# Token stage: four rooms for the image rows in place of two

### What does this kernel compute?

```python
def _L0_tok_ref(x, conv_w, conv_b):        # x: (16, 64, 64, 128) f32
    y = lax.conv_general_dilated(x, conv_w, window_strides=(1, 1), padding=[(1, 1), (1, 1)],
                                 dimension_numbers=('NHWC', 'HWIO', 'NHWC'), feature_group_count=C) + conv_b
    y = lax.reduce_window(y, jnp.float32(0.0), lax.add, (1, POOL, POOL, 1), (1, STRIDE, STRIDE, 1), 'VALID') / jnp.float32(POOL * POOL)
    b = y.shape[0]
    ct = y.reshape(b, -1, C)
    return ct
...
h = _L0_tok_ref(x, L0_tok_conv_w, L0_tok_conv_b)
h = jnp.concatenate([h, txt], axis=1)      # txt: (16, 128, 128)
...
```

### What does the change do?

`xin` gets four rooms, each with its own semaphore. Image n goes into room n mod 4, and its load waits for the sums of image n - 4. The other buffers (`inner`, `folded`, `parts`, `txt`, `ptxt`, the windows) keep two slots, and VectorE's wait for its `inner` slot is still for the sums of image n - 2. The stage's share of on-chip memory grows by 32 KB per partition.

```diff
--- before.py
+++ after.py
@@ -484,9 +484,10 @@
             for c, (part_c, dc) in enumerate(((0, 0), (1, 0), (2, 0), (2, -1), (1, 1)))]
     ON_VECTOR = 17
     PAIRS = B // 2
+    ROOMS = 2 * SLOTS
     with ExitStack() as ctx:
         sb, ps, sem = allocators(nc, ctx, "tok")
-        xin = sb("xin", [P, 2, 32, C])
+        xin = sb("xin", [P, ROOMS, 32, C])
         inner = sb("inner", [P, 2, 4, C])
         folded = sb("folded", [P, 2, 4, 3, C])
         tap_diag = sb("tap_diag", [P, len(TAPS) - ON_VECTOR, P])
@@ -496,7 +497,7 @@
         parts = ps("parts", [P, 2, 2, 512])
         ptxt = ps("ptxt", [P, 2, 512])
         pacc = ps("pacc", [P, 2, 512])
-        x_loaded = [sem(f"x_loaded{u}") for u in range(2)]
+        x_loaded = [sem(f"x_loaded{u}") for u in range(ROOMS)]
         txt_loaded = [sem(f"txt_loaded{u}") for u in range(2)]
         inner_ready, parts_done, txt_done, copied, txt_copied, weighted, order, stored = (
             sem(n) for n in ("inner_ready", "parts_done", "txt_done", "copied", "txt_copied", "weighted", "order",
@@ -514,31 +515,33 @@
 
         @block.sync
         def _(sp):
-            with sp.Fori(0, B // 2) as i:
-                for u in range(2):
-
-                    sp.wait_ge(parts_done, 2 * i + u + 1)
-                    sp.dma_start(xin[:, u, :, :].rearrange("p j c -> p (j c)"),
-                                 x_v[bass.ds(2 * i + u, 1)].rearrange("a p f -> (a p) f")).then_inc(x_loaded[u], 16)
-                    sp.wait_ge(txt_done, 2 * i + u + 1)
+            with sp.Fori(0, B // ROOMS) as i:
+                for room in range(ROOMS):
+                    n, u = ROOMS * i + room, room % 2
+
+                    sp.wait_ge(parts_done, n + 1)
+                    sp.dma_start(xin[:, room, :, :].rearrange("p j c -> p (j c)"),
+                                 x_v[bass.ds(n, 1)].rearrange("a p f -> (a p) f")).then_inc(x_loaded[room], 16)
+                    sp.wait_ge(txt_done, n + 1)
                     sp.dma_start(txt[:, u, :],
-                                 R.ins["txt"][bass.ds(2 * i + u, 1)].rearrange("a t c -> (a t) c")).then_inc(
+                                 R.ins["txt"][bass.ds(n, 1)].rearrange("a t c -> (a t) c")).then_inc(
                         txt_loaded[u], 16)
 
         @block.tensor
         def _(pe):
-            pe.sem_inc(parts_done, SLOTS)
+            pe.sem_inc(parts_done, ROOMS)
             pe.sem_inc(txt_done, SLOTS)
             pe.sem_inc(taken, SLOTS)
 
-            def sums(i, u):
+            def sums(i, u, pair):
+                room = 2 * pair + u
                 pe.wait_ge(txt_loaded[u], 16 * i + 16)
                 pe.wait_ge(txt_copied, 2 * i + u + 1)
                 pe.transpose(ptxt[:, u, 0:C], txt[:, u, :], R.c("ident")).then_inc(txt_done, 1)
                 pe.wait_ge(inner_ready, 2 * i + u + 1)
                 pe.wait_ge(copied, 2 * i + u + 1)
                 for jq in range(4):
-                    for part, lhsT in enumerate((inner[:, u, jq, :], xin[:, u, 8 * jq, :], xin[:, u, 8 * jq + 7, :])):
+                    for part, lhsT in enumerate((inner[:, u, jq, :], xin[:, room, 8 * jq, :], xin[:, room, 8 * jq + 7, :])):
                         a = (jq % 2) * 3 * PART + part * PART
                         last = pe.matmul(parts[:, u, jq // 2, a:a + PART], lhsT, R.c("rows"), start=True, stop=True)
                 last.then_inc(parts_done, 1)
@@ -553,17 +556,17 @@
                                      stop=(k == len(TAPS) - ON_VECTOR - 1))
                 last.then_inc(tapped, 1)
 
-            sums(0, 0)
-            sums(0, 1)
+            sums(0, 0, 0)
+            sums(0, 1, 0)
             pe.wait_ge(diag_built, 1)
             with pe.Fori(0, PAIRS // 2 - 1) as i:
                 for pair in range(2):
-                    sums(2 * i + pair + 1, 0)
+                    sums(2 * i + pair + 1, 0, 1 - pair)
                     taps(2 * i + pair, pair)
-                    sums(2 * i + pair + 1, 1)
-            sums(PAIRS - 1, 0)
+                    sums(2 * i + pair + 1, 1, 1 - pair)
+            sums(PAIRS - 1, 0, 1)
             taps(PAIRS - 2, 0)
-            sums(PAIRS - 1, 1)
+            sums(PAIRS - 1, 1, 1)
             taps(PAIRS - 1, 1)
 
         @block.gpsimd
@@ -581,10 +584,10 @@
             def reduce(i, pair):
                 for u in range(2):
                     n = 4 * i + 2 * pair + u
-                    dve.wait_ge(x_loaded[u], 32 * i + 16 * pair + 16)
-
-                    dve.wait_ge(parts_done, n + 1)
-                    v = xin[:, u, :, :].rearrange("p (q r) c -> p q r c", r=8)
+                    dve.wait_ge(x_loaded[2 * pair + u], 16 * i + 16)
+
+                    dve.wait_ge(parts_done, n + 1 + ROOMS - SLOTS)
+                    v = xin[:, 2 * pair + u, :, :].rearrange("p (q r) c -> p q r c", r=8)
                     dve.tensor_tensor(folded[:, u, :, :, :], v[:, :, 1:4, :], v[:, :, 4:7, :], ALU.add).then_inc(
                         half_folded, 1)
                     dve.wait_ge(half_folded, 2 * n + 1)
@@ -639,7 +642,7 @@
                         act.wait_ge(txt_done, 4 * i + 2 * pair + u + 1 + SLOTS)
                         act.copy(R.hT[:, bass.ds(4 * i * T + (2 * pair + u) * T + IMG_TOKENS, TXT_TOKENS)],
                                  ptxt[:, u, 0:C]).then_inc(txt_copied, 1)
-                        act.wait_ge(parts_done, 4 * i + 2 * pair + u + 1 + SLOTS)
+                        act.wait_ge(parts_done, 4 * i + 2 * pair + u + 1 + ROOMS)
                         for bank in range(2):
                             for part in range(3):
                                 src = parts[:, u, bank, 0:6 * PART].rearrange("p (q k) -> p q k", q=2)
```

### Where does the old version spend its time?

The page is one execution under the profiler, slowest core; times in us unless marked ns, Lnnn a source line. Parts: engine busy times, 40 slices in busy tenths (PEclk is TensorE's granted clock), DMA queues, the critical chain, the costliest instruction groups (busy, mean ns, idle before and its releaser), DMA issues. The chain is left out here.

```text
span 3377.8 us, 36616 instructions
## 1 busy us (share of the span) xinstructions
PE 1827.2 (54%) x9065; PEld 1213.6 (36%) x9065; DVE 2037.0 (60%) x5727; ACT 825.0 (24%) x1965; POOL 594.2 (18%) x671
## 2 busy tenths in 40 slices
PE   4757982954339988142762322222323775388760
PEld 4724551632226643041431212212222432266550
DVE  5745752335865652322339999999998136355652
ACT  1143431523003322110431120111212431133220
POOL 0002212031330000325000000000000004752516
PEclk6678996967559998575886666666666887699985
DMA  6535432101046613033118000000000110254432
GB/s 233 209 86 90 103 88 77 37 28 61 19 53 128 131 41 124 12 99 42 54 35 292 0 0 0 0 0 0 0 1 0 38 55 30 80 149 126 131 95 57
DMA packets 287679, 236.92 MB, mean 70 GB/s; under 512 B 71483, under 2 KB 264152, under 8 KB 285198
## 3 DMA queue, kind: packets, MB, share of 16 engines
q1 hardware_dynamic: 234254, 184.06, 18.7%
q10 hardware_dynamic: 39424, 24.41, 3.8%
q0 software_dynamic: 13824, 26.43, 3.1%
HBM read 145.14 MB, written 83.23 MB: 68 GB/s over the span
## 5 line engine op out<-in xcount | busy, mean ns | idle before, releaser
L1109 PE MATMUL a_pO<-a_prob,a_vrow 96*32 96x192 f32 x1024 | 214.6, 333 | 3.6 <-ACT a_prob L1177 3.5
L2076 PE MATMUL f3b_up<-f_w_up,f3b_xt 128*128 x540 | 180.7, 417 | 34.8 <-DVE f3b_xt L2129 27.7
L1218 DVE TENSOR_REDUCE a_peak<-a_pS 96x2 f32<-96x384 f32 x256 | 131.0, 550 | 113.6 <-PE a_pS L1068 60.1
L1177 ACT ACTIVATE a_prob<-a_pT 96x384 f32<-96x384 f32 x256 | 122.5, 486 | 186.0 <-PE a_pT L1098 176.2
L3668 POOL TENSOR_TENSOR hT<-f_y,hT 128x128 f32 (+1 forms) x24 | 10.9, 455 | 815.9 <-ACT f_y L3793 815.9
L2135 DVE TENSOR_TENSOR f3b_hidden<-f3b_up,f3b_first 128x128 f32<-128x128 f32 x270 | 78.7, 291 | 119.1 <-ACT f3b_first L2114 118.2
L2114 ACT ACTIVATE f3b_first<-f3b_up 128x128 f32<-128x128 f32 x270 | 75.0, 278 | 302.7 <-PE f3b_up L2076 298.9
L3820 DVE MATCH_REPLACE8 f_sel_proc<-f_top,f_sel_proc 128x256 f32<-128x256 f32 x360 | 144.8, 410 | 0.0
L3689 PE MATMUL f_turn<-cst,f_sel_proc 128*128 128x128 f32 x48 | 13.4, 434 | 229.6 <-DVE f_sel_proc L3847 229.6
L3813 DVE MAX8 f_top<-f_sel_proc 128x8 f32<-128x256 f32 x360 | 134.1, 415 | 0.0
L3689 PE MATMUL f_turn<-cst,f_sel_in 128*128 128x128 f32 x96 | 23.6, 427 | 197.4 <-DVE f_sel_in L3832 197.4
(11 more groups left out here) (605 smaller groups left out, 5231.5 us busy)
## 6 DMA issues: line engine op xcount, KB each, us to landing
tok_xin<-in_x_dram SPq DMA_DIRECT2D x16, 2048.0 KB
f_xs<-zeros SPq DMA_DIRECT2D x43, 512.0 KB, 4.7
f3b_x<-f_xs SPq DMA_DIRECT2D x270, 64.0 KB
f_ys<-f3b_y SPq DMA_DIRECT2D x270, 64.0 KB
a_qA<-parts ACTq DMA_DIRECT2D x112, 96.0 KB, 3.3
a_kA<-parts ACTq DMA_DIRECT2D x112, 96.0 KB, 3.1
a_final<-scratch SPq DMA_DIRECT2D x80, 96.0 KB, 2.1
scratch<-a_o SPq DMA_DIRECT2D x128, 48.0 KB, 2.7
```

The source lines that it names most:

```text
L1109: last = pe.matmul(to, vrow[:, n % 2, half, h, :], prob[:, h % 2, half, :], start=(half == 0), stop=(half == 1))
L1177: act.activation(prob[:, h % 2, :, :], pT[:, h % 2, 0:2 * T].rearrange("p (a t) -> p a t", a=2), ACT.Exp, scale=scale).then_inc(exp_done, 1)
L1218: dve.tensor_reduce(peak[:, n % 2, :, h], pS[:, h % 2, 0:2 * T].rearrange("p (a t) -> p a t", a=2), AX, ALU.max).then_inc(max_done, 1)
L2076: pe.matmul(up[:, b % 2, 0:2 * F], xt[:, b % 2, :], w_up[:, :, :, :].rearrange("p e k f -> p (e k f)")[:, bass.ds(e * (2 * F), 2 * F)], st ...
```

### What were the times without the change?

| what | value |
|---|---|
| median of 3 runs | 3379.04 us (3371.0 to 3385.19) |
| the profiled execution's own time | 3379.61 us |
| its span | 3377.8 us |
| VectorE busy | 2037.0 us, 60% of the span |
| TensorE matmul busy | 1827.2 us, 54% |
| first of the 16 image loads issued | at 20.73 us |
| last of the 16 image loads issued | at 150.15 us |
| last instruction of VectorE in the token stage starts | at 180.60 us |

### Faster or slower?

Change in run time: -0.69%.

The kernel takes 3356.86 us (median of 14 runs, 3348.51 to 3371.48) against 3381.93 us before (14 runs): a ratio of 0.9931, 95% interval 0.9918 to 0.9944, or 25 us less. The profiled execution has a span of 3351.6 us.

The account below looks back on a forecast made before the run. VectorE was taken to bound the token stage: of 34.2 us of image-load waits, 23 us could go, less 2 us for new TensorE waits, so 21 us off. Predicted 3358 us, range 3349 to 3373.

Parts of the forecast that it names:

- VectorE bounds the stage, and its own work of 15.1 us a pair is the new period: Token stage: VectorE sets the pace; its own 15.1 us a pair becomes the period in place of 17 to 19 us.
- The DMA engines can follow: Token stage loads: at 337 GB/s, a pair's 4.2 MB takes 12.5 us, so DMA keeps up.
- The third image lands about 40 us, the fourth about 46 us, and some 6 us of wait stay in the filling: Start of token stage: third image about 40 us, not 45.13; fourth near 46, still waited for; 23 us can go.
- 2 us are given back to new waits on TensorE: Token stage: TensorE's slack shrinks, so new VectorE waits on it cost 2 us of the saving.
- The text load ahead in the queue holds an image load: Load queue: an image load stays behind a text load awaiting an earlier transpose, so starts only one to two images earlier.
- The strongest rival: Token stage: TensorE takes over at clock 0.50, 17.8 us a pair; kernel about 3382 us; called unlikely, no chance of its own.

### Why was the prediction right, with two terms of its sum off?

The forecast was 21 us less, 3358 us; measured were 25 us less, 3356.86 us. That the time came within 1 us is partly luck: the forecast started from 3379.04 us, the median of the first 3 runs, and over 14 runs the kernel before took 3381.93 us, so the saving was 4 us larger than forecast. **The main cause: each image load is issued earlier, so VectorE, which sets the pace of the token stage, no longer waits for images once the rooms are full.** Its waits for loads fell from 34.2 to 9.4 us, and the last VectorE instruction of the stage moved from 180.60 to 155.78 us, by the same 24.8 us. With four rooms kept but each load held back until the sums of the image two before, the waits were 34.0 us, the stage ended at 180.90 us, and the kernel took 1.0005 times the time before (0.9986 to 1.0025).

- *VectorE bounds the stage, and its own work of 15.1 us a pair is the new period.* Right: 14.7 and 15.0 us in turn. With two more taps a pair on VectorE, 7.4 us of added work, the stage ended 7.2 us later.
- *The DMA engines can follow.* Right. The forecast took 337 GB/s from the stretch of 20.7 to 28.5 us of the kernel before. That stretch holds the start-up of the first load, so it was too low: the first four folds (VectorE's first addition on an image) now start at 28.77, 33.89, 39.12 and 44.24 us, 5.1 to 5.2 us apart, and 2.097 MB in 5.12 us is 410 GB/s. The kernel before had shown this rate already, in the 5.09 us between its first two folds, each of which waited for its load:

```profile
28.54 1.76 DVE L588 TENSOR_TENSOR tok_folded<-tok_xin 128x1536 f32<-128x1536 f32 x1 [3.48 <-DMA tok_xin<-in_x_dram]
...
33.63 1.76 DVE L588 TENSOR_TENSOR tok_folded<-tok_xin 128x1536 f32<-128x1536 f32 x1 [1.88 <-DMA tok_xin<-in_x_dram]
```

- *The third image lands about 40 us, the fourth about 46 us, and some 6 us of wait stay in the filling beyond the first two images.* The sizes were off, for the rate just named: 39.1 and 44.2 us, and 3.9 us of wait. So 2 us more were won there than forecast.
- *2 us are given back to new waits on TensorE.* Mis-sized: nothing was given back. The margin was thin, though. In the pair that VectorE began at 55.82 us, TensorE's taps ran from 64.17 us for 5.54 us, to 69.71 us, and VectorE's addition of them started at 69.82 us. These two terms, 2 + 2 us, make the forecast's 21 us into the 25 us seen.
- *The text load ahead in the queue holds an image load.* Right: in the filling the fourth image's load went out at 30.19 us, just behind a text load that had waited for a transpose, though its room was free, and every later image load left less than 1 us behind a text load too. The loads of the fifth to sixteenth image still went out 14.7 to 18.3 us ahead of their folds. The hold cost nothing: no later fold waited, and from 28.80 us on, while the fourth load was held, the DMA engines were full (row in the last section).
- *The strongest rival: TensorE takes over because its clock falls to 0.50.* It did not come. Its price of 3382 us was also too high by its own terms: with nothing won after the start, the 5 us that the forecast saw won there (the third image at 40 us and not at 45.13 us) would leave about 3374 us. Rows of the kernel after, four stretches of one pair each (length, busy us of TensorE, weight loads, VectorE, ScalarE and GpSimd, granted clock, DMA share, GB/s):

```profile
55.80:70.80 15.00, 12.04 (x53) 11.81 (x54) 13.62 (x24) 3.86 (x18) 0.00 (x0) 0.66 0.63 264
70.80:85.50 14.70, 11.82 (x81) 11.46 (x80) 13.63 (x24) 3.42 (x16) 0.00 (x0) 0.88 0.94 349
85.50:100.50 15.00, 12.04 (x63) 11.82 (x64) 13.63 (x24) 3.85 (x18) 0.00 (x0) 0.66 0.66 248
100.50:115.20 14.70, 12.26 (x57) 11.91 (x56) 13.63 (x24) 3.40 (x16) 0.00 (x0) 0.65 0.69 281
```

The granted clock was 0.65 to 0.88, a mixture of its two levels of 1.2 and 2.4 GHz, where one stretch before had 0.69. That a busier TensorE would keep the clock from falling is not shown: its busy share rose from 0.72 in that stretch to between 0.80 and 0.83, and the clock was lower in three of these four stretches and higher in one. TensorE is busy some 12 us of 15, VectorE 13.6 us in every stretch: it has hardly a gap left. With two taps a pair moved from VectorE to TensorE, VectorE waited for the taps 1.22 and 1.64 us in two pairs, and 4.6 us of 7.4 us were won. So TensorE is the next limit, as the rival said, though without the fall of the clock to 0.50, and the change stopped just short of it.

How deep the loads must run was left open by the forecast. With the four rooms kept and each load issued after the sums of the image three before, the stage ended only 0.8 us later (1.2 us longer, from its first fold), all of it in the filling; the kernel took 0.9906 times the time before (0.9876 to 0.9935). In the steady part the step from two images to three does all the work. The fourth room was never used to the full, as the text loads held the image loads back to about three images.

### What carries over to other kernels?

Two rooms for a load hide it only if the room is given back a whole load time before the data are wanted. Here a room was held by the fold and then by the matmuls behind it, from the third image on a load took 7.8 to 8.8 us from its issue to the fold that waited for it, and 2.1 to 4.3 us of it stuck out in each of the six later pairs. The idle time "until DMA" of the engine that sets the pace bounds what earlier loads can win: of its 34.2 us, 9.4 us stayed in the filling, and the rest was the gain of the stage to within half a microsecond. Before counting on it, check three things in the rows: that DMA carries the new rate, that the next engine in line has room (here 0.1 us in one pair), and what else the issuing queue waits for, since a load behind another load's wait does not profit from a free room. Then count one room fewer: here three images of depth gave all but about 1 us.

### What did the hardware show that was not expected?

- Four image loads in a row landed at about 410 GB/s (2.097 MB every 5.12 us). In this stretch of the kernel after, the DMA engines' share was 1.02 and they moved 426 GB/s:

```profile
28.80:44.00 15.20, 12.44 (x58) 12.15 (x59) 9.39 (x9) 3.15 (x14) 0.00 (x0) 1.00 1.02 426
```

  The Trainium skill, "DMA: Bandwidth & Descriptors", section Specifications, gives 435 GB/s as the ceiling of the fabric and about 358 GB/s for the memory of one core; this trace comes near the first and passes the second. The Trainium skill, "Perfetto Trace Analysis", section Roofline, says that a core working alone may pull more than its share, up to about 435 GB/s. The trace agrees: with one core at work the filling ran at 426 GB/s.
- In that stretch the granted clock is shown as 1.00, yet the matmuls of the image sums ran no faster than in the kernel before in a stretch shown as 0.50 (35.5 to 54.0 us). The first of these rows is of the kernel after, the second of the kernel before (timelines):

```profile
42.95 1.06 PE L546 MATMUL tok_parts<-cst,tok_xin 128*128 128x60 f32 x4
```

```profile
50.15 1.06 PE L543 MATMUL tok_parts<-cst,tok_xin 128*128 128x60 f32 x4
```

  With 15 taps on VectorE the same stretch is shown at 0.50, with TensorE as busy as in the row above (12.48 us against 12.44 us):

```profile
28.80:44.00 15.20, 12.48 (x59) 12.19 (x59) 9.36 (x9) 3.17 (x14) 0.00 (x0) 0.50 1.01 423
```

  What this means for how the clock is recorded stays open; nothing above rests on the clock of this stretch.
- The part of the kernel that no run touched (from the next stage's first ScalarE instruction to the end of the span) took 3193.9 to 3203.4 us over the traces of the two kernels and of the four runs, a scatter of 9.5 us. That is more than a third of the effect, and the reason why the runs with two taps more and two taps fewer on VectorE were read from the stage in the trace and not from the whole time.
